# An adaptive-norm transformer layer on eight cores: token rows turned on TensorE, modulation by two engines, and the maxima's causal mask inside VectorE's maximum

## The chip, the cores and the metric

The kernel runs on the 8 cores of one Trainium2 chip. Each core computes the 256 of the 2,048 tokens whose number modulo 8 is the core's own; keys and values of all 2,048 tokens are computed on every core. The metric is the device time in microseconds of the slowest core.

## What is computed

```python
mod = (_silu(c) @ wmod)                      # c: 1 x 1024, wmod: 1024 x 6144
sa, ca, ga, sb, cb, gb = six rows of 1024
ga, gb = sign * max(|.|, 0.25)
h = layernorm(x) * (1 + ca) + sa             # x: 2048 x 1024
q, k, v = h @ Wq, h @ Wk, h @ Wv             # 32 query heads, 8 key/value heads of 32
q, k = rope(q), rope(k)
attn = softmax(where(causal, q k^T / sqrt(32), min))
x = x + ga * ((attn @ v) @ Wo)
h = layernorm(x) * (1 + cb) + sb
x = x + gb * (top-1 of 8 experts, low rank: up(weight * down(h)))
```

Everything is float32. The exactness comes from products of a leading and a remaining part: three products (leading by leading, leading by rest, rest by leading) stand for one.

## The kernel before

The five engines have an order of work each, written out by hand, with semaphores between them; nothing is planned by a program. The work has four stages.

*Start.* `c` is made into rows on all partitions (L905, L1397, L641). VectorE multiplies each 128 x 1024 piece of the turned modulation weights by them and sums (`modulate`, L759, one instruction and the reading of its accumulator). There are 48 such rows; 8 (the scale `ca`) give `scale_attn` (L910), by which ScalarE and VectorE split the keys' and values' weights (L575, L764); 8 more (the shift `sa`) give `bias_weights` (L929, L930), for the bias products (`bias_part`, L1204, and `bias_pick`, L1217). SP loads the rows into a ring of three buffers.

*Chunks.* The 2,048 tokens are four chunks of 512. For each, the turned `x` comes from memory in four quarters (`raw_ring`, by GpSimd's DMA queue, L1136); ScalarE copies the leading part (L585), GpSimd subtracts it (L1124). The token rows themselves come as well (L434, ring of three), for the layer norm's statistics on VectorE (`row_stats`, L788, L789; `norms`, L795 to L812), which TensorE turns (`turn_stats`, L1226, L1227). TensorE then makes the keys of a chunk (`keys`, 48 products of 512 columns), the values of its four tiles (`values`, 24 products of 256 columns each; L1233) and closes both with a product of statistics and bias (`finish_keys`, L1257; `finish_values`). VectorE multiplies keys by cosine and sine (`rope_products`, L850, L851), GpSimd combines (L1141, L1142), ScalarE takes the leading part (L621), VectorE the rest (L856), SP stores both. On VectorE the order in a chunk is: products, rows' statistics of the next chunk, rest of the rotation, modulation rows (6 a chunk, three of them at its end), `stat_rows` (L817 to L826), `scale_trig` (L841).

*Queries.* Four units of queries with Wq in eight quarters (`load_raw` of SP), then stacks of keys and queries are read back from memory (`load_keys`, `load_queries`).

*Heads.* Eight groups, 14 steps each. For each group TensorE makes 18 blocks of scores for the maxima (`max_unit`, L1327) in two banks. In a block with a diagonal a second product adds the causal mask (L1330): identity by `mask_qk`, 256 columns in bf16. VectorE takes the maximum of a block (`take_max`, L872 for one piece, L876 for two). Twelve blocks of a group have no diagonal, four end on one (512 keys), two hold two pieces of 256 keys, each a diagonal. Then come scores (L1347, L1351), exponentials (ScalarE, L707), sums (GpSimd, L1190) and products with the values (L1370). Blocks of the next groups stand between the steps (`MAX_AFTER`). Three modulation rows stand at steps 8 to 10 of the first group (`MOD_STEPS`). The projection with Wo (L1453) and the second half of the layer follow.

## Time and profile before

| what | us |
|---|---|
| median of 3 runs | 467.81 (467.19 to 473.75) |
| the profiled execution, its own time | 465.13 |
| its span on core 1, the slowest | 463.3 |
| TensorE busy, share of the span | 374.9 (81%) |
| VectorE | 310.1 (67%) |
| GpSimd | 202.6 (44%) |
| ScalarE | 161.2 (35%) |
| moved by DMA | 75.50 MB, mean 163 GB/s |

The profile is of one execution on its slowest core. In its rows PE is TensorE's products, PEld its weight loads, DVE is VectorE, ACT ScalarE, POOL GpSimd and SP the queue of most DMAs; a q behind the name is the engine's issuing side. L is a line of the kernel. The granted clock of TensorE is 1.00 at 2.4 GHz and 0.50 at 1.2 GHz. "Idle before" is the time in which the engine stood still ahead of the instruction, with what released it.

### The profile page before, as it was taken

The numbers are of one execution on the slowest core, as the hardware profiler recorded it, in microseconds if no ns is written. First come the engines' busy times: TensorE is split into PE (matmuls) and PEld (weight loads), VectorE is DVE, ScalarE is ACT, GpSimd is POOL, SyncE is SP. The second block draws the span as 40 slices with busy tenths as digits, with TensorE's granted clock in tenths as the row PEclk, the third lists the DMA queues.
The fourth block names the chain that finished last, engine by engine and source line by source line (L and its number), as shares of the span: only waits on it lengthen the run. The fifth ranks groups of instructions, "written<-read, shape, count | busy, mean of one in ns | idle before, by whom it ended". The sixth has DMA issues, their size and how long they took to land.

```text
span 463.3 us, 8371 instructions; the slowest of 8 cores (455.3 to 463.3 us)
## 1 busy us (share of the span) xinstructions
PE 374.9 (81%) x3369; PEld 267.0 (58%) x3369; DVE 310.1 (67%) x545; ACT 161.2 (35%) x273; POOL 202.6 (44%) x141
## 2 busy tenths in 40 slices
PE   3029444799939996999687987999999999989976
PEld 3028402678817962878364755565666656657864
DVE  2676643999759976967656678767676767610385
ACT  2141302052133052061411253555555555453221
POOL 1415600175327250252110086759586866886200
PEclk9999855699967998799987798999999999999998
DMA  7999996688878847679694214631505051010202
GB/s 172 294 298 301 260 278 186 220 290 251 220 262 243 269 153 265 180 226 286 175 266 106 92 46 97 195 87 64 150 2 149 12 139 48 4 48 0 93 0 91
DMA packets 29798, 75.50 MB, mean 163 GB/s; under 512 B 3632, under 2 KB 13120, under 8 KB 28864
## 3 DMA queue, kind: packets, MB, share of 16 engines
q1 hardware_dynamic: 27024, 65.02, 45.9%
q0 software_dynamic: 2736, 9.96, 8.9%
q8 instruction: 26, 0.43, 0.4%
q14 instruction: 12, 0.10, 0.1%
HBM read 67.59 MB, written 7.35 MB: 162 GB/s over the span
## 4 chain that ended last, share of the span: by engine, by line
PE 38%; DVE 10%; DMA 10%; POOL 4%; issue 3%; ACT 1%; SPq 1%; DVEq 0%; POOLq 0%; ACTq 0%
PE psum_banks L1327 10%; PE psum_banks L1370 7%; PE psum_banks L1347 7%; PE psum_banks L1453 5%; DMA raw_ring<-in_wq 4%; DVE products L759 3%; DMA q_stack<-q_split 2%; POOL prob_sums L1190 2%; DVE part_max L872 2%; PE psum_banks L1385 2%; DMA x_rows<-in_x_rows 2%; PE psum_banks L1330 2%; PE psum_banks L1233 1%; PE psum_banks L1351 1%; DMA wmod_ring<-in_wmod_t 1%
## 5 line engine op out<-in xcount | busy, mean ns | idle before, releaser
L872 DVE TENSOR_REDUCE part_max<-psum_banks 128x1 f32<-128x512 f32 x128 | 86.3, 686 | 35.8 <-PE psum_banks L1327 22.1
L707 ACT ACTIVATE probs<-psum_banks 128x1024 f32<-128x1024 f32 (+6 forms) x112 | 74.7, 686 | 93.8 <-PE psum_banks L1351 87.4
L759 DVE CUSTOM_DVE_ANT_0 products<-wmod_ring,c_rows 128x1024 f32<-128x1024 f32 x48 | 78.0, 1624 | 31.4 <-DMA wmod_ring<-in_wmod_t 27.1
L1327 PE MATMUL psum_banks<-k_stack,q_by_sub 96*128 96x512 f32 (+1 forms) x160 | 72.9, 473 | 14.3 <-DVE part_max L872 9.4
L1190 POOL TENSOR_TENSOR prob_sums<-prob_sums,probs 128x896 f32<-128x896 f32 (+4 forms) x40 | 76.1, 1903 | 6.0 <-POOL prob_sums L1190 0.4
L1233 PE MATMUL psum_banks<-split_ring,w_kv 128*128 128x512 f32 x192 | 49.7, 419 | 23.2 <-DVE w_kv L764 23.2
L1141 POOL TENSOR_TENSOR rotated<-c_wide 128x256 f32<-128x256 f32 x12 | 13.6, 1134 | 123.7 <-DVE c_wide L851 96.2
L1124 POOL TENSOR_TENSOR split_ring<-raw_ring,split_ring 128x1024 fp32r<-128x1024 f32 x16 | 40.4, 2526 | 49.7 <-ACT split_ring L585 49.6
L1347 PE MATMUL psum_banks<-q_stack,k_stack 97*128 97x512 f32 (+4 forms) x192 | 57.2, 365 | 2.0 <-ACT probs L707 2.0
L1233 PEld LDWEIGHTS psum_banks<-split_ring,w_kv 128*128 128x128 f32 x192 | 38.5, 204 | 33.0 <-issue 24.3
L1233 PE MATMUL psum_banks<-w_kv,split_ring 128*128 128x256 f32 x384 | 53.1, 298 | 0.0
L1233 PEld LDWEIGHTS psum_banks<-w_kv,split_ring 128*128 128x128 f32 x384 | 50.3, 204 | 3.7 <-issue 2.4
L1327 PEld LDWEIGHTS psum_banks<-k_stack,q_by_sub 96*128 96x128 f32 x160 | 32.1, 203 | 28.5 <-DVE part_max L872 20.0
L1370 PE MATMUL psum_banks<-probs,v_all 128*32 128x256 f32 (+15 forms) x1024 | 41.7, 286 | 0.0
L1347 PEld LDWEIGHTS psum_banks<-q_stack,k_stack 97*128 97x128 f32 x192 | 35.0, 194 | 9.7 <-issue 4.1
L888 DVE RECIPROCAL o_rec<-psum_banks 128x64 f32<-128x64 f32 x32 | 15.8, 526 | 26.3 <-PE psum_banks L1390 26.3
L621 ACT ACTIVATE rotated_hi<-rotated 128x512 fp32r<-128x512 f32 x12 | 7.6, 631 | 70.5 <-POOL rotated L1142 70.5
L1233 PE MATMUL psum_banks<-x_own,split_ring 128*128 128x256 f32 x192 | 30.3, 312 | 0.0
L1370 PEld LDWEIGHTS psum_banks<-probs,v_all 128*32 128x32 f32 x1024 | 23.1, 109 | 11.2 <-ACT probs L707 4.3
L1233 PEld LDWEIGHTS psum_banks<-x_own,split_ring 128*128 128x128 f32 x192 | 27.4, 213 | 3.4 <-issue 2.8
L1351 PE MATMUL psum_banks<-masks_bf 128*128 128x32 bf16 (+1 forms) x192 | 26.7, 191 | 0.0
L585 ACT ACTIVATE split_ring<-raw_ring 128x1024 fp32r<-128x1024 f32 x16 | 16.6, 1057 | 24.8 <-DMA raw_ring<-in_x_t 24.8
(144 smaller groups left out, 517.2 us busy)
## 6 DMA issues: line engine op xcount, KB each, us to landing
wmod_ring<-in_wmod_t SPq DMA_DIRECT2D x48, 512.0 KB, 7.2
raw_ring<-in_x_t POOLq DMA_DIRECT2D x16, 512.0 KB, 8.0
x_rows<-in_x_rows SPq DMA_DIRECT2D x16, 512.0 KB, 10.4
k_stack<-k_split SPq DMA_DIRECT2D x8, 512.0 KB, 5.3
wo_raw<-in_wo SPq DMA_DIRECT2D x8, 512.0 KB, 6.0
raw_ring<-in_wq SPq DMA_DIRECT2D x5, 512.0 KB, 7.4
v_all<-in_wkv SPq DMA_DIRECT2D x4, 512.0 KB, 10.6
trig<-in_trig SPq DMA_DIRECT2D x8, 256.0 KB, 8.5
```

The costliest lines, as they stand in the source:

```text
L585: nc.scalar.activation(split[:, q % SPLIT_RING, 0], raw[:, q % RAW_RING], ACT.Copy).then_inc(hi_done, 1)
L707: nc.scalar.activation(dst, src, ACT.Exp, scale=SCORE_SCALE).then_inc(prob_ready, 1)
L759: nc.vector.tensor_tensor_reduce(junk[:], wm[:, i % MOD_RING], c_bc[:], 1.0, 0.0, ALU.mult, ALU.add, accum_out=mod[:, m:m + 1]).then_inc(w ...
L872: ins = nc.vector.tensor_reduce(part_max[:, s, key:key + 1], bank, op=ALU.max, axis=AX.X)
L1124: nc.gpsimd.tensor_tensor(split[:, q % SPLIT_RING, 1], raw[:, q % RAW_RING], split[:, q % SPLIT_RING, 0].bitcast(F32), ALU.subtract).then_ ...
L1190: nc.gpsimd.tensor_tensor(acc[:, :, kb * OWNB:], first, tile(kb), ALU.add).then_inc(sum_added, 1)
L1233: last = nc.tensor.matmul(dst, lhs(l, kt), rhs(r, kt), start=first and i == 0, stop=False)
L1327: last = nc.tensor.matmul(bank[:, col:col + n], q_sub[g % 2][:, s], ks[v][0:STACK, key:key + n], start=True, stop=not diagonal)
L1347: nc.tensor.matmul(dst, ks[v][:, kb * P:(kb + 1) * P], qs[v][:, j:j + per_bank, OWN - w:], start=True, stop=False)
L1351: last = nc.tensor.matmul(dst, ident_b, mask, start=False, stop=True)
L1370: last = nc.tensor.matmul(psum[j * HD:(j + 1) * HD, bank, OWN - w:OWN], v_all[:, kb, g * HD:(g + 1) * HD], probs[:, t % NP, at + j * w:at ...
L1453: last = nc.tensor.matmul(psum[:, PROJ_BANK[t] + half], l[:, g, rows], r[:, g, cols], start=g == 0 and i == 0, stop=g == KVH - 1 and i == 2)
```

## The change

The turned `x` is no longer loaded. TensorE turns the token rows, which the ring (now of five) holds anyway, four transposes of 128 x 128 a column tile (`turn_rows_of`), into banks 6 and 7 by turns; ScalarE copies the leading part from there (`x_hi`), VectorE subtracts it (`x_lo`), GpSimd's subtraction is gone. For chunks 1 to 3 three pairs of column tiles are turned between the value tiles of the chunk before, and the last pair after the first two column tiles of the chunk's keys.

The scale and the shift are made on TensorE: weights in four pieces of 2 MB (`w_first`), a product with `c` in 32 columns (`first_row_product`), a copy of the row by VectorE, and four one-column products a piece that sum and turn it (`first_columns`). The other 32 rows stay on VectorE: 8 a chunk, two before the last turned tiles and six at the chunk's end, the last 8 while the queries' weights are split; none is left for the heads. Their ring has two buffers, and their loads go through GpSimd's queue behind its two rotations of a chunk. `c` is spread to all partitions through memory.

The mask products of the maxima are gone. VectorE adds the mask and takes the maximum in one instruction for each piece with a diagonal, and writes the sum back into the bank; a two-piece block takes two instructions.

```diff
-MOD_ORDER = [part * KT + kt for part in (CA, SA, GA, GB, SB, CB) for kt in range(KT)]
...
-MOD_PER_CHUNK = 6
-MOD_RING = 3
...
+MOD_ORDER = [part * KT + kt for part in (GA, GB, SB, CB) for kt in range(KT)]
+MODS = len(MOD_ORDER)
+MOD_GATES = 2 * KT
+MOD_PER_CHUNK = MODS // 4
+MOD_RING = 2
...
-RAW_RING, NAT_RING, SPLIT_RING = 3, 3, 6
+RAW_RING, NAT_RING, SPLIT_RING = 3, 5, 6
...
+            def load_first(m):
+                wait_past(sp, row_made, m - 1)
+                sp.dma_start(w_first[:, m % 2], io["wmod_first"][m]).then_inc(first_in[m % 2], 16)
 
             def load_rows(t):
                 wait_past(sp, nat_used, t - NAT_RING + 1)
+                wait_past(sp, x_turned, ((t - NAT_RING) // TPC + 1) * KT)
                 sp.dma_start(x_nat[:, t % NAT_RING], io["x_rows"][t * P:(t + 1) * P, :]).then_inc(nat_in[t % NAT_RING], 16)
...
+                load_rows(t)
+            sp.dma_start(small[:], io["consts"][:, P:]).then_inc(const_in, 16)
+            sp.dma_start(masks[:], io["masks"]).then_inc(const_in, 16)
+            load_first(0)
+            load_first(1)
+            for j in range(QPI):
                 src = io["wkv"][j * KPQ * P:(j + 1) * KPQ * P, :]
                 sp.dma_start(wkv_raw[:, j * KPQ:(j + 1) * KPQ], src.rearrange("(k p) n -> p k n", p=P)).then_inc(wkv_in[j], 16)
-            sp.dma_start(small[:], io["consts"][:, P:]).then_inc(const_in, 16)
-            sp.dma_start(masks[:], io["masks"]).then_inc(const_in, 16)
-            for t in range(TPC):
-                load_mods(2)
+            load_first(2)
+            load_first(3)
+            for t in range(TPC, TPC + NAT_RING):
                 load_rows(t)
+            sp.wait_ge(column_made, FIRST_ROWS)
             load_trig(0)
             load_trig(1)
...
+            def x_hi(n, kt):
+
+                i = n * KT + kt
+                q, k = divmod(i, KPQ)
+                act.wait_ge(x_turned, i + 1)
+                if q >= SPLIT_RING and k == 0:
+
+                    act.wait_ge(ring_free, q - SPLIT_RING + 1)
+                    act.wait_ge(own_done, q - SPLIT_RING + 1)
+                nc.scalar.activation(split_tile(q, 0, k), psum[:, TURN_BANK[k]], ACT.Copy).then_inc(x_hi_done, 1)
...
+                    x_hi(n + 1, 1)
                 rope_hi(2 * n + 1)
                 if n + 1 < NCH:
+                    x_hi(n + 1, 2)
+                    x_hi(n + 1, 3)
                     root(n + 1)
                 values_out(n, 0)
                 if n + 1 == NCH:
                     copy_bias(1)
-                split_hi((n + 1) * QPI + 2)
-                split_hi((n + 1) * QPI + 3)
-                values_out(n, 1)
-                if n + 1 == NCH:
+                    split_hi(XQ + 2)
+                    split_hi(XQ + 3)
+                    values_out(n, 1)
                     bias_leading(1)
+                    split_hi(XQ + QPI)
...
+            def x_lo(n, kt):
+
+                i = n * KT + kt
+                q, k = divmod(i, KPQ)
+                dve.wait_ge(x_hi_done, i + 1)
+                nc.vector.tensor_tensor(split_tile(q, 1, k), psum[:, TURN_BANK[k]], split_tile(q, 0, k).bitcast(F32),
+                                        ALU.subtract).then_inc(xlo_done, 1)
...
-                    ins = nc.vector.tensor_reduce(part_max[:, s, key:key + 1], bank, op=ALU.max, axis=AX.X)
-                else:
-                    cells = [s * CELLS + s // 2 for s, *_ in pieces]
-                    dst = part_max[:].rearrange("p s e -> p (s e)")[:, cells[0]:cells[1] + 1:cells[1] - cells[0]]
-                    ins = nc.vector.tensor_reduce(dst, bank.rearrange("p (e k) -> p e k", e=2), op=ALU.max, axis=AX.X)
+                for s, key, n, col, diagonal in pieces:
+                    cell = part_max[:, s, key // (2 * SUBKEYS):key // (2 * SUBKEYS) + 1]
+                    if diagonal:
+                        ins = nc.vector.tensor_tensor_reduce(bank[:, col:col + n], bank[:, col:col + n], mask_qk[:, 2 * SUBKEYS - n:], 1.0, LOWEST,
+                                                             ALU.add, ALU.max, accum_out=cell)
+                    else:
+                        ins = nc.vector.tensor_reduce(cell, bank, op=ALU.max, axis=AX.X)
...
+            def copy_row(m):
+                dve.wait_ge(row_made, m + 1)
+                nc.vector.tensor_copy(first_row[:, m % 2], psum[:, 2 + m % 2]).then_inc(row_copied, 1)
+
+            def columns_of(m):
+                return psum[:, 2, m % 2 * (KT // 2):(m % 2 + 1) * (KT // 2)]
+
+            for m in range(2):
+                copy_row(m)
+            dve.wait_ge(column_made, 2)
+            for m in range(2):
+                nc.vector.tensor_scalar_add(ca1[:, m * (KT // 2):(m + 1) * (KT // 2)], columns_of(m), 1.0).then_inc(ca_ready, 1)
...
+                    x_lo(n + 1, 0)
+                    x_lo(n + 1, 1)
+                    rope_lo(2 * n)
                     row_stats(tile + 2)
-                    rope_lo(2 * n)
-                    more_modulation(1)
+                    x_lo(n + 1, 2)
+                    x_lo(n + 1, 3)
                     row_stats(tile + 3)
                     norms(n + 1)
+                    x_lo(n + 1, 4)
+                    x_lo(n + 1, 5)
                     rope_lo(2 * n + 1)
                     more_modulation(2)
+                    x_lo(n + 1, 6)
+                    x_lo(n + 1, 7)
                     stat_rows(n + 1)
                     scale_trig(2 * n + 2)
                     scale_trig(2 * n + 3)
-                    more_modulation(MOD_PER_CHUNK - 3)
...
-                if t in MOD_STEPS:
-                    more_modulation(1)
-                if t == MOD_STEPS[-1] + 1:
+                if t == LAST_POST + 1:
...
+            def load_mod(i):
+                wait_past(pool, wm_used, i - MOD_RING + 1)
+                m = MOD_ORDER[i]
+                pool.dma_start(wm[:, i % MOD_RING], io["wmod_t"][m * P:(m + 1) * P, :]).then_inc(wm_in[i % MOD_RING], 16)
...
                 rotate(2 * n)
                 rotate(2 * n + 1)
-                for q in range((n + 1) * QPI + 2, min(XQ, (n + 2) * QPI + 2)):
-                    split_lo(q)
-                if n == NCH - 2:
-                    pool.wait_ge(xlo_done, XQ)
-                    load_raw(XQ + RAW_RING - 1)
+                for i in range(n * MOD_PER_CHUNK + MOD_RING, min(MODS, (n + 1) * MOD_PER_CHUNK + MOD_RING)):
...
+            def turn_rows_of(n, kts):
+
+                for kt in kts:
+                    i = n * KT + kt
+                    if kt == 0:
+                        for t in range(n * TPC, (n + 1) * TPC):
+                            pe.wait_ge(nat_in[t % NAT_RING], 16 * (t // NAT_RING + 1))
+                    wait_past(pe, xlo_done, i - len(TURN_BANK) + 1)
+                    for j in range(TPC):
+                        src = x_nat[:, (n * TPC + j) % NAT_RING, kt * P:(kt + 1) * P]
+                        last = nc.tensor.transpose(psum[:, TURN_BANK[kt % KPQ], j * P:(j + 1) * P], src, ident[:])
+                    last.then_inc(x_turned, 1)
+
...
                     last = nc.tensor.matmul(bank[:, col:col + n], q_sub[g % 2][:, s], ks[v][0:STACK, key:key + n],
-                                            start=True, stop=not diagonal)
-                    if diagonal:
...
+            def first_row_product(m):
+                pe.wait_ge(first_in[m % 2], 16 * (m // 2 + 1))
+                for kk in range(KT):
+                    at = kk % 4 * HD
+                    last = nc.tensor.matmul(psum[at:at + HD, 2 + m % 2], c_pad[:, kk], w_first[:, m % 2, kk], start=kk < 4, stop=kk >= KT - 4)
+                last.then_inc(row_made, 1)
+
+            def first_columns(m):
+                pe.wait_ge(row_copied, m + 1)
+                for i in range(KT // 2):
+                    at = m % 2 * (KT // 2) + i
+                    last = nc.tensor.matmul(psum[:, 2, at:at + 1], first_row[:, m % 2, i * P:(i + 1) * P], ones[:, 0:1], start=True, stop=True)
+                last.then_inc(column_made, 1)
...
+            turn_stats(0)
+            pe.wait_ge(c_pad_ready, 1)
+            first_row_product(0)
+            first_row_product(1)
+            pe.wait_ge(zeros_ready, 2)
+            first_columns(0)
+            first_columns(1)
             keys(0)
+            pe.wait_ge(ca_ready, 2)
+            first_row_product(2)
+            first_row_product(3)
+            first_columns(2)
+            first_columns(3)
+            pe.wait_ge(shift_ready, 2)
             values(0, 0)
-            values(0, 1)
             pe.wait_ge(modl_ready, 1)
-            pe.wait_ge(cbc_ready, 1)
             for kt in range(KT):
...
+                    more = n + 1 < NCH
+                    if more and j:
+                        turn_rows_of(n + 1, (2 * j - 2, 2 * j - 1))
```

## Rows read from the trace of the kernel before

**Rows 1.** The cores, span and mean granted TensorE clock

```profile
core 1: 463.3 us, clock 0.915
```

**Rows 2.** Busy us (and count) of PE, PEld, DVE, ACT, POOL by stage; clock, DMA share, GB/s

```profile
0.00:28.60 28.60, 3.79 (x16) 3.49 (x16) 14.48 (x19) 4.63 (x5) 8.78 (x13) 1.00 0.86 244
...
51.60:86.00 34.40, 12.19 (x39) 4.32 (x39) 19.51 (x46) 5.91 (x14) 4.59 (x4) 0.55 0.83 244
86.00:117.00 31.00, 31.00 (x179) 26.03 (x179) 29.28 (x49) 9.13 (x20) 16.51 (x12) 0.95 0.80 238
117.00:153.80 36.80, 28.85 (x147) 22.25 (x146) 28.72 (x48) 9.01 (x20) 15.84 (x12) 0.81 0.80 234
...
262.40:431.60 169.20, 159.63 (x2276) 104.97 (x2276) 104.75 (x180) 89.57 (x134) 120.83 (x73) 0.99 0.28 77
```

**Rows 3.** Timeline of the start: start us, us, engine, line, operation

```profile
28.65 0.17 DVE L910 TENSOR_SCALAR scale_attn<-modulation 128x8 f32<-128x8 f32 x1
...
63.85 3.64 PE L1204 MATMUL psum_banks<-v_all,bias_weights 128*32 128x512 f32 x16 [12.28 <-DVE bias_weights L930]
...
84.37 1.22 PE L1257 MATMUL psum_banks<-stat_stack,bias_stack 6*128 6x512 f32 x2 [5.12 <-DVE stat_stack L821]
```

**Rows 4.** Timeline, VectorE's rotary products of chunks 0, 1 and 3

```profile
85.97 0.68 DVE L850 TENSOR_TENSOR c_wide<-psum_banks,trig_scaled 128x512 f32<-128x512 f32 x1
86.57 0.68 DVE L851 TENSOR_TENSOR c_wide<-psum_banks,trig_scaled 128x512 f32<-128x512 f32 x1
...
116.98 0.68 DVE L850 TENSOR_TENSOR c_wide<-psum_banks,trig_scaled 128x512 f32<-128x512 f32 x1
...
187.01 0.69 DVE L850 TENSOR_TENSOR c_wide<-psum_banks,trig_scaled 128x512 f32<-128x512 f32 x1 [0.38 <-issue]
```

**Rows 5.** Groups by line: busy us, mean ns of one, idle before and releaser

```profile
L872 DVE TENSOR_REDUCE part_max<-psum_banks 128x1 f32<-128x512 f32 x128 | 86.3, 686 | 35.8 <-PE psum_banks L1327 22.1 <-PE psum_banks L1330 11.6
...
L1330 PE MATMUL psum_banks<-masks_bf 128*128 128x256 bf16 x64 | 18.7, 301 | 0.0
```

**Rows 6.** Timeline of single instructions: modulation rows, turned statistics, transposes

```profile
78.00 1.23 DVE L759 CUSTOM_DVE_ANT_0 products<-wmod_ring,c_rows 128x1024 f32<-128x1024 f32 x1 [3.86 <-DMA wmod_ring<-in_wmod_t]
...
79.38 1.23 DVE L759 CUSTOM_DVE_ANT_0 products<-wmod_ring,c_rows 128x1024 f32<-128x1024 f32 x1
...
135.92 0.79 PE L1226 MATMUL psum_banks<-identity,rstd_wide 128*128 128x128 f32 x2 [7.95 <-DVE rstd_wide L812]
...
138.55 3.66 DVE L759 CUSTOM_DVE_ANT_0 products<-wmod_ring,c_rows 128x1024 f32<-128x1024 f32 x1
...
445.27 1.03 PE L1488 MATMUL psum_banks<-identity,x_normed 128*128 128x128 f32 x8
...
451.58 1.97 PE L1488 MATMUL psum_banks<-identity,x_normed 128*128 128x128 f32 x8 [2.22 <-DVE x_normed L1075]
```

**Rows 7.** DMA issues: out, in, queue, count, KB each, median us to landing

```profile
raw_ring<-in_x_t POOLq DMA_DIRECT2D x16, 512.0 KB, 8.0
...
wo_raw<-in_wo SPq DMA_DIRECT2D x8, 512.0 KB, 6.0
```

**Rows 8.** The chain of waits before the heads: start us, us, what

```profile
196.49 5.43 DMA wmod_ring<-in_wmod_t
```

**Rows 9.** The same chain in the heads

```profile
269.25 0.97 PE psum_banks L1370 x16
...
277.48 1.62 DVE products L759
...
279.63 2.08 DVE products L759
...
293.89 0.97 PE psum_banks L1370 x16
...
314.43 0.97 PE psum_banks L1370 x16
...
349.19 0.13 PE psum_banks L1330
```

More of the change, by code:

```diff
@@ L1578 @@
     x = a["L0_attn_x"].reshape(T, D)
+    parts = a["L0_wmod"].reshape(P, KT, 6, 2, CH)
     shared = {
@@ L1585 @@
         "c": a["L0_c"],
-        "wmod_t": a["L0_wmod"].reshape(P, KT, 6 * D).transpose(2, 1, 0).reshape(6 * D, D),
+        "wmod_t": a["L0_wmod"].T,
+        "wmod_first": np.stack([parts[:, :, part, half] for part in FIRST_PARTS for half in range(2)]),
     }
```

258 lines of the change are left out of this document (119 added, 139 removed).

## The prediction

> **What bounds the kernel now.** I read in this order: the cores, the busy time by stage, the timeline of the start, the timeline around each start of a chunk's rotary step, the groups of instructions, the transfers, and the chain of waits over the heads. The profile is that of the slowest core, core 1 [rows 1]. Its span is 463.3 us and the profiled execution took 465.1, so 1.8 us lie outside the span; the median of the runs, 467.8, is 2.7 us above that execution, and I add this 2.7 at the end. The stages [rows 2] say that TensorE is nearly always busy from 262.4 to 431.6 us (159.6 of 169.2 us), that it idles most from 51.6 to 86 us (12.2 of 34.4 us, granted clock 0.55), and that in a chunk (31.0 and 36.8 us are the lengths of the first two) both TensorE and VectorE work for 28.7 to 31 us. So before the heads the end is set by whichever of the two in-order engines is late; in the heads by TensorE.
>
> The start [rows 3]: the attention scale exists at 28.65 us, the shift's rows only at 63.8, when TensorE takes up the bias, and the first keys are finished at 84.4. VectorE's rotary products start at 85.97, 116.98 and, three chunks later, 187.01 [rows 4]: 101.0 us for three chunks, 33.7 each.
>
> **Part 1, the start.** Before: 16 modulation rows on VectorE, then weights, bias, statistics. After: 2.1 MB of token rows first, then 4 MB of weights for the scale, 2 MB of keys' weights, 4 MB for the shift. The stretch from 0 to 28.6 us moved 244 GB/s [rows 2], 7 MB; at that rate the scale's weights (6.2 MB with what is ahead of them) are in at about 26 us and the shift's (12.3 MB) at 50, at a tenth more at 46. TensorE's order is now turning (32 transposes, 8 in 1.97 us at the half clock [rows 6], so 8 us, but each pair waits for ScalarE and VectorE, 0.6 us each, so some 1.3 us a column tile: 12 to 23 us), then the statistics, which wait for the norms (to about 28, +5 at the half clock = 33), then two row products of 8 matmuls each. Their nearest row is the 3.64 us bias product at the half clock [rows 3], half that at the full one: 37 to 40. Copy, columns and scale add 2: scale ready at 40 to 41 instead of 28.65. Keys from 43 to 56, two more products and columns to 62.5, values of one tile to 67, bias parts, copies and the pick 7: rotary products at 74.3 instead of 85.97. **Term: -11.7.** Bounds: -19 if every product runs at the full clock and none waits for its bytes; 0 if the bytes come as late as the rows do now. One value tile (3.1 us) that was done here moves into chunk 0, where TensorE is not the limit (below).
>
> **Part 2, a chunk.** TensorE gains 32 transposes, 8 in 1.03 us at the full clock [rows 6], 4.1 us, so 33 us of work. GpSimd loses its subtractions; with them goes what they cost VectorE (a modulation row beside one took 3.66 us instead of 1.23 [rows 6]). VectorE gains 8 subtractions at 0.6 us, the step from one such instruction to the next [rows 4], 4.9 us. ScalarE's 8 copies of 0.6 replace 4 of 1.06. In sums VectorE has 29 us a chunk, under TensorE's 33. But it works in order, and I follow the order from the start T of the rotary products: products, a row's statistics, products after the rotation on GpSimd (T+2.9, as 85.97 to 88.9 now), statistics (5.3), two subtractions (6.5), rest of the rotation (7.1), statistics (8.3). ScalarE's copy of tiles 2 and 3 stands behind its rotary copy, which waits for the second rotation: 10.5; subtractions to 11.8, statistics and norms to 15.8, tiles 4 and 5 (behind TensorE's third and fourth value tile) to 17.7, two modulation rows to 21, tiles 6 and 7 to 24, then a wait until TensorE has the statistics turned (25.6) and ScalarE has copied them (26.3), statistic rows to 27.9, tables to 29.2. TensorE waits in between for some 10 us, and after such a wait it worked at the half clock (four pairs of statistics from 135.92, after 7.95 us of idleness, at 0.79 us a pair [rows 6]): about 2 us. So **31 us** for all but the last six modulation rows.
>
> Those six are the crux. A row costs 1.38 us (78.00 to 79.38 [rows 6]), six in sequence 8.3. But the ring has two buffers instead of three and the loads come from GpSimd's queue, each when the row two before it is used. With L from the end of a row to the start of the next one in its buffer, six rows take 5.5 + 2 L. A 512 KB load took 8.0 us (median) from GpSimd's queue in the busy stretches, and 6.0 (Wo, from SP's queue) in the heads with the engines 28% busy [rows 7]; the one on the chain at 196.49 took 5.43 [rows 8]. The token rows of the next chunk land before this block starts, so I take it for the light case, 5.2, and 0.2 of semaphores: L 5.4, block 16.3. Bounds: 8.3 (a load is never late) and 21.9 (L 8.2). **A chunk then is 31 + 16.3 = 47.3 us; three are 141.9 against 101.0. Term: +40.9.** Behind the waiting rows stand the next rotary products, and behind these GpSimd's rotation, ScalarE's copies of turned rows (in order behind the rotary copy) and TensorE, which stops at the third column tile of the next turning.
>
> The trace shows 5.4 to 8.0 us for such a load [rows 7, 8]. The Trainium skill, "DMA: Bandwidth & Descriptors", section "Anatomy of one DMA", fits a load from GpSimd's queue as 2.0 us plus its bytes at 436 GB/s. For 512 KB this is an estimate of 3.2 us by that page, and the sum would be 12 us lower, 479. The rows of this case are all longer, so the sum doesn't use it.
>
> **Part 3, from 187 to the heads.** No turning here, and TensorE comes 14 us ahead. VectorE's modulation row between the two rotary remainders now waits for a load that GpSimd issues only after its second rotation: 7 us later than now for that row, some 3 us for what follows; SP's first key load also waits for all 32 rows. Against it, three query weight quarters are loaded a chunk early. **Term: +3** (bounds -5, as TensorE is ahead, and +8, the second wait in full).
>
> **Part 4, the heads.** Three modulation rows leave head 0: 1.62 and 2.08 us on the chain, and the first head took 24.6 us from its first value step (269.25 to 293.89) where the next took 20.5 (to 314.43) [rows 9]. **Term: -4.1** (bounds 0 and -4.1). The masks: 8 products a head leave TensorE, 64 in all [rows 5], 0.13 us each on the chain [rows 9]; of 256 columns the next weight load comes bare, so 0.1. Some 46 of them lie in the heads: **-4.5** (bounds -6.5 and +3). VectorE's 18 maxima of 0.69 us a head [rows 5] become 12 such, 4 with mask on 512 and 4 on 256 elements. Their instruction isn't in the trace on PSUM; the modulation's sibling takes 1.23 for 1,024 elements plus 0.08 for its sum [rows 6], the reduction 0.69 for 512 [rows 5]. I take 0.77 and 0.50: +1 us a head on an engine 62% busy [rows 2]; above, 1.23 each.
>
> **Sum:** 465.1 - 11.7 + 40.9 + 3 - 4.1 - 4.5 = 488.7; with 2.7 for the median **491 us**, slower. Its own range is 478 to 504 (L from 4.5 to 6.5, start from -16 to -6).
>
> **Rivals.**
> - A, loads keep pace (17%): the ring's loads land before VectorE wants them. Then a block is 8.3 and a chunk 39.3, +16.9: with +1 in part 3, 466 us, no measurable change. For it: the engines are nearly free in the block. Against it: no load in rows 7 or 8 is near the 1.4 us it would need.
> - B, TensorE paces the chunks (10%): this is the faster side. VectorE's busy sum, 29, is under TensorE's 33. If its waits inside a chunk fall into TensorE's own work, from the point where its chain is under 33 us a chunk, three chunks take 99.3: -1.7, part 3 nothing, 446 us. Against it: both the block and the inner waits would have to vanish.
> - C, the start gives nothing (17%): 4 MB of weights in 2 MB pieces arrive after the turned rows' own chain, and the row products begin late. Part 1 is 0, the rest stands: 503 us.
> - D, the masked maximum is as long as the sibling's 1,024-element row (6%): +4.9 us a head on VectorE, which then holds TensorE by 2 us a head: 13 + 4.5 more, 508 us.
>
> **Numbers.** 50% stands with the forecast. A measurement tells about 2% (9.4 us) from no change. Faster needs B: 0.10. Within 2%: A and a little of the forecast's lower tail, 0.18. Slower: the rest, 0.72. The range runs from 460, which takes in A, to 508; B and the far end beyond D are left out, some 15%.
>
> **What would show it.** Right: rotary products at about 74, 121, 169 and 216 us; between the tables of a chunk and the next rotary products some 16 us with six modulation rows, of which two pairs wait for transfers; TensorE idle for some 10 us a chunk and at the half clock after it; no mask products in the maxima; heads of about 19.8 us with head 0 like the others. Wrong: loads from GpSimd's queue that land in 3 us, rotary products 33 us apart, or a scale that is ready before 35 us.

## The result and the profile after

The changed kernel takes 503.76 us (median of 4 runs, 499.67 to 505.4) beside 469.02 for the kernel before on the same chip: a ratio of 1.069, 95% interval 1.058 to 1.081. It is slower, as forecast, by 34.7 us where 23 were forecast; 503.76 lies inside the range of 460 to 508. In some executions of every kernel here the cores of one die or of both ran at a lower granted clock and longer; medians and ranges are of all executions, ratios only of the others. The profiled execution took 505.4 us. Its slowest core is again core 1, and all terms below are differences on it unless another core is named.

The cores of the changed kernel, span and mean granted TensorE clock (for [rows 1]):

```profile
core 1: 503.6 us, clock 0.881
core 2: 490.0 us, clock 0.908
```

Its busy time by stage, columns as in [rows 2] (busy us and count of PE, PEld, DVE, ACT, POOL; granted clock, DMA share, GB/s). The cuts are the starts of the rotary products, then the first value step and head 5:

```profile
69.65:123.98 54.33, 37.65 (x231) 31.80 (x229) 28.06 (x61) 9.23 (x24) 6.59 (x11) 0.85 0.57 168
123.98:168.53 44.55, 33.70 (x198) 28.60 (x198) 28.16 (x60) 9.35 (x24) 7.08 (x12) 0.88 0.50 163
168.53:213.19 44.66, 37.98 (x227) 31.17 (x227) 28.15 (x62) 11.74 (x28) 7.08 (x12) 0.89 0.41 127
213.19:301.30 88.11, 59.61 (x300) 44.20 (x301) 59.12 (x112) 20.31 (x32) 17.16 (x20) 0.81 0.54 158
```

VectorE works 28 us in a chunk, 29 before [rows 2], but a chunk is now 54.3 or 44.6 us long and the DMA engines are *less* busy than before (0.41 to 0.57 against 0.80). Nothing is full: something waits in turn. VectorE's timeline of the changed kernel in the second chunk, from the tables (L853) over the block of six modulation rows (L771) to the next rotary products (L862):

```profile
152.16 1.29 DVE L853 TENSOR_TENSOR trig_scaled<-trig,psum_banks 128x512 f32<-128x512 f32 x2
153.36 1.22 DVE L771 CUSTOM_DVE_ANT_0 wmod_ring<-wmod_ring,c_rows 128x1024 f32<-128x1024 f32 x1
...
154.76 1.23 DVE L771 CUSTOM_DVE_ANT_0 wmod_ring<-wmod_ring,c_rows 128x1024 f32<-128x1024 f32 x1 [0.17 <-DVE modulation L771]
...
159.75 1.22 DVE L771 CUSTOM_DVE_ANT_0 wmod_ring<-wmod_ring,c_rows 128x1024 f32<-128x1024 f32 x1 [3.75 <-DMA wmod_ring<-in_wmod_t]
...
161.20 1.23 DVE L771 CUSTOM_DVE_ANT_0 wmod_ring<-wmod_ring,c_rows 128x1024 f32<-128x1024 f32 x1 [0.22 <-DMA wmod_ring<-in_wmod_t]
...
165.28 1.23 DVE L771 CUSTOM_DVE_ANT_0 wmod_ring<-wmod_ring,c_rows 128x1024 f32<-128x1024 f32 x1 [2.85 <-DMA wmod_ring<-in_wmod_t]
...
167.38 1.23 DVE L771 CUSTOM_DVE_ANT_0 wmod_ring<-wmod_ring,c_rows 128x1024 f32<-128x1024 f32 x1 [0.87 <-DMA wmod_ring<-in_wmod_t]
...
168.53 0.69 DVE L862 TENSOR_TENSOR by_trig<-psum_banks,trig_scaled 128x512 f32<-128x512 f32 x1
```

Two rows are there, then two pairs are waited for: 15.2 us from 153.36 to 168.53, 15.4 in the third chunk. In the first chunk one row alone was waited for 13.75 us:

```profile
69.65 0.67 DVE L862 TENSOR_TENSOR by_trig<-psum_banks,trig_scaled 128x512 f32<-128x512 f32 x1
...
115.06 1.23 DVE L771 CUSTOM_DVE_ANT_0 wmod_ring<-wmod_ring,c_rows 128x1024 f32<-128x1024 f32 x1 [13.75 <-DMA wmod_ring<-in_wmod_t]
```

The chain of waits of the changed kernel in the heads (for [rows 9]; 16 products are a value step of a head):

```profile
303.52 0.97 PE psum_banks L1410 x16
...
333.69 0.97 PE psum_banks L1410 x16
...
353.47 0.97 PE psum_banks L1410 x16
```

The first head takes 30.2 us (24.6 before), the next 19.8 (20.5 before).

Across all eight cores I read these times from VectorE's timeline: the first rotary products, those of chunks 1 to 3, the last ones ahead of the heads, and the first and the last normalised head. Medians of the eight cores of each profiled execution, in us (all numbers of this table are differences of starts in those timelines):

```
kernel              start  chunk 0  chunk 1  chunk 2  to last rotary  to first head  7 heads
before               83.6     30.3     35.6     32.4            78.7           37.8    133.6
after                69.8     50.4     45.6     44.2            88.7           39.5    130.2
e1 mask alone        83.0     30.7     34.9     32.5            77.0           35.5    130.1
e2 mask undone       69.9     50.4     46.1     44.1            91.1           35.0    133.4
e3 block unloaded    70.0     36.0     37.1     37.6            91.1           39.5    130.2
e4 block out         70.0     30.8     31.6     33.4            89.2           41.4    130.3
e5 spread            70.0     37.3     40.9     34.5            98.2           39.9    130.2
e6 three buffers     70.2     46.3     41.5     40.7            82.2           38.3    130.2
e7 late addition     69.4     49.7     44.9     43.9            88.9           31.0    130.2
e8 wq later          69.7     44.8     49.5     43.8            87.8           39.2    130.2
e9 rotation first    69.6     50.0     45.4     44.0            84.4           37.9    130.1
e10 all of it        69.6     36.6     38.0     35.0            72.0           31.0    129.6
e11 early addition   69.8     37.6     38.1     34.7            71.2           39.8    130.2
```

The change gains 13.8 us at the start and 3.4 in seven heads, and loses 41.9 in three chunks, 10.0 up to the last rotary products and 1.7 in the first head: 36.4 in sum.

### The profile page after: what moved, and what is told of

Its sections match the earlier page's. It is cut to its first block, busy times and chain, and to the rows that moved or that the text cites. A ratio compares the mean times of both kernels' runs of the same rounds, so it can differ in the third digit from the quotient of the medians.

```text
span 503.6 us, 8729 instructions; the slowest of 8 cores (490.0 to 503.6 us)
## 1 busy us (share of the span) xinstructions
PE 400.2 (79%) x3513; PEld 291.8 (58%) x3513; DVE 292.0 (58%) x633; ACT 160.6 (32%) x288; POOL 160.7 (32%) x140
## 4 chain that ended last, share of the span: by engine, by line
PE 36%; DVE 9%; DMA 5%; issue 5%; POOL 4%; ACT 1%; SPq 0%; POOLq 0%; DVEq 0%; ACTq 0%
PE psum_banks L1369 10%; PE psum_banks L1410 7%; PE psum_banks L1387 6%; PE psum_banks L1514 5%; DMA wmod_ring<-in_wmod_t 2%; PE psum_banks L1425 2%; POOL prob_sums L1217 2%; PE psum_banks L1260 2%; DVE wmod_ring L771 2%; DVE part_max L896 2%; DMA k_split<-rotated_hi 1%; DVE split_ring L776 1%; DMA q_split<-rotated_lo 1%; POOL k_stack L1194 1%; PE psum_banks L1391 1%
## 5 line engine op out<-in xcount | busy, mean ns | idle before, releaser
L896 DVE TENSOR_REDUCE part_max<-psum_banks 128x1 f32<-128x512 f32 x96 | 65.5, 690 | 28.2 <-PE psum_banks L1369 26.5
L1162 POOL DMA_DIRECT2D wmod_ring<-in_wmod_t x32 | 17.0, 533 | 165.9 <-DVE modulation L771 126.2
L771 DVE CUSTOM_DVE_ANT_0 wmod_ring<-wmod_ring,c_rows 128x1024 f32<-128x1024 f32 x32 | 39.6, 1239 | 43.2 <-DMA wmod_ring<-in_wmod_t 42.3
L1276 PE MATMUL psum_banks<-identity,x_rows 128*128 128x128 f32 x128 | 23.5, 341 | 47.8 <-DVE split_ring L870 35.4
L1369 PEld LDWEIGHTS psum_banks<-k_stack,q_by_sub 96*128 96x128 f32 x160 | 31.8, 209 | 31.1 <-issue 12.8
L893 DVE CUSTOM_DVE_ANT_0 psum_banks<-psum_banks,masks_bf 128x512 f32<-128x512 f32 (+1 forms) x64 | 35.2, 570 | 24.4 <-PE psum_banks L1369 24.3
L1276 PEld LDWEIGHTS psum_banks<-identity,x_rows 128*128 128x128 f32 x128 | 18.4, 174 | 51.6 <-DVE split_ring L870 37.7
L1387 PEld LDWEIGHTS psum_banks<-q_stack,k_stack 97*128 97x128 f32 x192 | 37.7, 205 | 10.7 <-issue 4.0
L1410 PE MATMUL psum_banks<-probs,v_all 128*32 128x256 f32 (+15 forms) x1024 | 43.2, 295 | 0.0
L1260 PE MATMUL psum_banks<-x_own,split_ring 128*128 128x256 f32 x192 | 33.4, 333 | 6.3 <-DVE split_ring L776 6.3
L1260 PEld LDWEIGHTS psum_banks<-x_own,split_ring 128*128 128x128 f32 x192 | 31.1, 238 | 11.1 <-DVE split_ring L776 6.5
L1167 POOL TENSOR_TENSOR rotated<-by_trig 128x256 f32<-128x256 f32 x12 | 9.3, 776 | 85.1 <-DVE by_trig L863 65.9
```

The source lines that it names most:

```text
L771: nc.vector.tensor_tensor_reduce(wm[:, i % MOD_RING], wm[:, i % MOD_RING], c_bc[:], 1.0, 0.0, ALU.mult, ALU.add, accum_out=mod[:, m:m + 1] ...
L893: ins = nc.vector.tensor_tensor_reduce(bank[:, col:col + n], bank[:, col:col + n], mask_qk[:, 2 * SUBKEYS - n:], 1.0, LOWEST, ALU.add, ALU ...
L896: ins = nc.vector.tensor_reduce(cell, bank, op=ALU.max, axis=AX.X)
L1162: pool.dma_start(wm[:, i % MOD_RING], io["wmod_t"][m * P:(m + 1) * P, :]).then_inc(wm_in[i % MOD_RING], 16)
L1260: last = nc.tensor.matmul(dst, lhs(l, kt), rhs(r, kt), start=first and i == 0, stop=False)
L1276: last = nc.tensor.transpose(psum[:, TURN_BANK[kt % KPQ], j * P:(j + 1) * P], src, ident[:])
```

## The experiments

**The mask alone (e1) and the mask undone (e2).** e1 is the kernel before with the masked maximum:

```diff
-                    if diagonal:
-                        last = nc.tensor.matmul(bank[:, col + n - SUBKEYS:col + n], ident_b, mask_qk, start=False, stop=True)
...
+                        ins = nc.vector.tensor_tensor_reduce(bank[:, col:col + n], bank[:, col:col + n], mask_qk[:, 2 * SUBKEYS - n:], 1.0, LOWEST,
+                                                             ALU.add, ALU.max, accum_out=cell)
```

> The kernel before with the maxima's mask moved into VectorE's maximum and nothing else. Theory (the masks are a small gain, and the loss is all in the chunks): a head takes 19.8 us instead of 20.5, as in the changed kernel, and the whole is 4 to 6 us faster, ratio 0.987 to 0.992. Rival (the added length on VectorE holds TensorE): heads of 21 us or more, ratio 1.01 or above.

468.26 us, ratio 0.994 (0.988 to 0.999): some 3 us faster where 4 to 6 were expected. e2 is the changed kernel with the products back:

> The changed kernel with the mask products back on TensorE and the plain maxima on VectorE. Theory: 4 to 6 us slower than the changed kernel, ratio to before 1.08, heads of 20.5 us. Rival (the missing products let TensorE's clock fall in head 0 and that costs more than they did): not slower than the changed kernel, ratio 1.06 to 1.07, head 0 at the full clock.

505.37 us, ratio 1.081 (1.073 to 1.089), beside 503.76 for the changed kernel, 1.6 us more where 4 to 6 were expected. A steady head is 0.8 us shorter with the masked maximum, in both pairs and on every core (20.55 to 19.8, heads 4 and 5); seven heads gain 3.5 us (e1 beside before) and 3.2 (the changed kernel beside e2). In the changed kernel this gain is lost in the first head: to its end e2 took 34.9 to 36.5 us on all eight cores, the changed kernel 32.6 to 41.4, 4.5 more in the median. That is why e2 isn't slower by more than 2 us; e7 and e11 return to it. The forms of the masked maximum in the changed kernel (groups by line, forms apart) show that a masked maximum on 512 keys takes as long as the plain one (and 0.14 us to read its accumulator), one on 256 keys 0.45 us:

```profile
L896 DVE TENSOR_REDUCE part_max<-psum_banks 128x1 f32<-128x512 f32 x96 | 65.5, 690 | 28.2 <-PE psum_banks L1369 26.5
L893 DVE CUSTOM_DVE_ANT_0 psum_banks<-psum_banks,masks_bf 128x512 f32<-128x512 f32 x32 | 22.1, 691 | 14.0 <-PE psum_banks L1369 13.8
L893 DVE CUSTOM_DVE_ANT_0 psum_banks<-psum_banks,masks_bf 128x256 f32<-128x256 f32 x32 | 13.0, 449 | 10.4 <-PE psum_banks L1369 10.4
```

**The block's loads (e3) and the block (e4).** Of each chunk's eight modulation rows the last six are the block. e3 leaves out their 18 loads and keeps their work (those rows of the modulation are then computed from stale weights); e4 leaves those 18 rows out altogether.

```diff
+BLOCK = [i for i in range(24) if i % 8 >= 2]
...
             def load_mod(i):
+                if i in BLOCK:
+                    return
```

> The changed kernel without the loads of the six modulation rows at the end of chunks 0 to 2 (18 loads; VectorE still multiplies and sums, on what the buffers hold, so those parts of the modulation are not the reference's). Theory (the ring's round trip is the loss): the block takes 8.3 us instead of 15.3 (26.4 in chunk 0), rotary products 37 to 38 us apart, in all 28 to 34 us less than the changed kernel, some 472 us, ratio 1.0 to 1.02. Rival (TensorE's transposes set the pace of the chunks): rotary products still about 44 us apart, ratio 1.06 to 1.07.

475.29 us, ratio 1.017 (1.009 to 1.025).

> The changed kernel with the six modulation rows at the end of chunks 0 to 2 left out, loads and work (18 of 48 rows are not computed; their columns are zero). Theory: VectorE's chain is then 29 to 30 us and TensorE's 33 us of work take over, rotary products 33 to 35 us apart, 10 to 13 us less than the run without the loads, some 460 us, ratio 0.97 to 0.99. Rival (VectorE's waits for turned tiles inside a chunk are the pace): rotary products still 37 us apart or more, as without the loads.

462.47 us, ratio 0.985 (0.968 to 1.002). So 28.5 of the changed kernel's 503.8 us are waits for those 18 loads; the three chunks fall from 140.2 to 110.7. The 18 rows' work, 24.8 us at 1.38 each, gives back only 12.8 in the kernel and 14.9 in the chunks (31.9 us each), because then TensorE paces them. Busy time by stage of e4, core 1, chunk 1: every microsecond is TensorE's.

```profile
101.10:132.70 31.60, 31.60 (x199) 26.58 (x200) 20.94 (x47) 9.37 (x24) 3.93 (x6) 1.00 0.62 209
```

**The same loads, spread over the chunk (e5).**

```diff
                     row_stats(tile + 1)
+                    more_modulation(1 if n else 0)
...
                     row_stats(tile + 2)
+                    more_modulation(1)
...
                     norms(n + 1)
+                    more_modulation(1)
...
-                    more_modulation(2)
+                    more_modulation(1)
                     x_lo(n + 1, 6)
                     x_lo(n + 1, 7)
+                    more_modulation(2)
...
-                    more_modulation(MOD_PER_CHUNK - 2)
+                    more_modulation(MOD_PER_CHUNK - 6)
```

> The changed kernel with the same 32 late modulation rows, two buffers and all loads, but the eight rows of a chunk spread over it (one each after the second and third tile's statistics, after the norms and after the second rotation's rest, two in the 4.6 us in which VectorE waits for the statistics' leading part, two behind the tables) instead of six in a row behind the tables. Theory (a buffer's round trip of about 5.5 us bounds rows that stand in a row, and only those): most of the loss goes without a byte less: chunks of 34 to 37 us instead of 44.6, the rotary products about 35 us apart, TensorE's idle time in a chunk down from 10 us to 2 or 3, the kernel at 474 to 483 us against 503.8. Rival 1 (the loads are slow because the chip's memory or the queue is full, whatever the order): the rows wait at their new places and hold the rests that stand behind them; chunks of 42 us or more, 495 us or more. Rival 2 (rows in the middle of a chunk hold TensorE's rows): chunks of 39 to 42 us, about 490.

487.47 us, ratio 1.044 (1.035 to 1.053). The chunks did what the theory said: 37.3, 40.9 and 34.5 us with not a byte less, 27.5 us together. But 9.5 of it were lost behind them, and the expected 474 to 483 us was missed for that reason. VectorE's wait for a load behind GpSimd's second rotation is no longer than in the changed kernel (6.26 us on core 4, 7.67 there on core 1). What moved is the last modulation row: the edit leaves one row more behind the chunks, and it comes to stand behind the second query unit's rotation. SP's first load of keys (L464) waits for all 32 rows. The last row and that load in the changed kernel (core 1, whose last chunk starts at 213.19), then in e5 (core 4, 188.86):

```profile
256.13 1.22 DVE L771 CUSTOM_DVE_ANT_0 wmod_ring<-wmod_ring,c_rows 128x1024 f32<-128x1024 f32 x1
257.49 0.50 SPq L464 DMA_DIRECT2D k_stack<-k_split  x1
```

```profile
241.68 1.22 DVE L771 CUSTOM_DVE_ANT_0 wmod_ring<-wmod_ring,c_rows 128x1024 f32<-128x1024 f32 x1
243.04 0.50 SPq L464 DMA_DIRECT2D k_stack<-k_split  x1
```

From the last chunk's rotary products to that load the cores took 44.8 us in the median in the changed kernel and 54.2 in e5: 9.4 of the 9.5 us.

**Three buffers (e6).**

```diff
-MOD_RING = 2
+MOD_RING = 3
...
-RAW_RING, NAT_RING, SPLIT_RING = 3, 5, 6
+RAW_RING, NAT_RING, SPLIT_RING = 3, 4, 6
```

> The changed kernel with three buffers for the modulation rows instead of two, paid for with four buffers for the token rows instead of five; the order of the work is untouched. Theory (round trip): of the block's six rows three wait loaded instead of two, and the later ones come three to a round trip: a block of about 11 us instead of 15.3, chunks of 40 us instead of 44.6 and of 54; the kernel at 485 to 490 us. Rival (bandwidth bounds the loads: three in flight take half as long again as two): the block stays at 14 to 15 us and the kernel at 500 to 504. That token rows come later with four buffers would show as a wait of VectorE's statistics for a token row, which there is none of now.

488.04 us, ratio 1.044 (1.033 to 1.054), as the round trip has it. A third buffer shortened each kind of chunk (by 4.1, 4.1 and 3.5 us) and, unforeseen, the stretch behind them by 6.5: the last row is done earlier, and the first load of keys comes 6.7 us earlier (38.1 after the last chunk's start). Loads in threes landed in 5.4 us (median) where pairs took 4.7; the gain of one more in flight is larger than that.

**The feed-forward scale later (e7).**

```diff
+CB1_STEP = 11
...
-                if t == LAST_POST + 1:
+                if t == CB1_STEP:

                     dve.wait_ge(wm_used, MODS)
```

> The changed kernel with the wait for the last modulation row, the feed-forward scale's addition and the copy behind it moved from step 4 of head 0 back to step 11, where the kernel before had them. Theory A (the addition, 2.07 us beside GpSimd's sums instead of 0.15, holds two maxima, TensorE waits 2 us for them and then falls to half its clock for 18 us): head 0 loses its stall, its clock stays where it was, and head 0 takes 21 to 24 us instead of 30 on the cores that showed the dip: 494 to 499 us. Theory B (the clock of head 0 falls because of what stands before it, the thin stretch from 213 to 301 us, and the 2 us stall is chance beside it): the stall at step 4 goes but head 0 still takes 27 to 30 us on five or six of the eight cores, and the kernel stays at 500 to 504.

501.07 us (494.56 to 504.59), ratio 1.068 (1.053 to 1.082): a gain in the median of 2.7 us, not told apart from none by itself. The cores tell more. From the last rotary products to the first normalised head the changed kernel took 32.6 or 32.7 us on two cores and 38.3 to 41.4 on six; e7 took 31.0 on six, 37.4 and 41.9 on two, and the slowest core, 7, is one of these two. Busy time by stage of the changed kernel in its first two heads (core 1), then of e7 in its first head on core 1 (31.0), then on core 7 (41.9):

```profile
303.52:333.69 30.17, 28.18 (x283) 17.79 (x286) 16.58 (x36) 11.78 (x18) 16.24 (x9) 0.66 0.45 129
333.69:353.47 19.78, 18.74 (x281) 12.12 (x285) 15.04 (x35) 11.32 (x18) 14.06 (x10) 1.00 0.29 71
```

```profile
310.00:320.00 10.00, 10.00 (x181) 6.90 (x178) 7.69 (x16) 5.70 (x9) 6.44 (x5) 1.00 0.67 181
```

```profile
310.00:320.00 10.00, 10.00 (x92) 6.34 (x91) 5.22 (x13) 2.07 (x4) 3.77 (x3) 0.55 0.15 54
320.00:330.00 10.00, 10.00 (x128) 6.58 (x125) 3.53 (x6) 4.14 (x5) 2.41 (x2) 0.50 0.85 240
```

At 0.50 TensorE is busy all the time and does less: it runs at 1.2 GHz for ten microseconds and more while working without a gap. On e7's two cores the addition can't be the cause: it stood 19.0 us behind the last rotary products, and the clock had fallen at 2 us for some 3 us and again at 12.

**The query weights later (e8).** The first three of their loads behind the second chunk's stores instead of ahead of them.

```diff
-                if n == 1:
-                    for q in range(XQ, XQ + RAW_RING):
-                        load_raw(q)
...
                     load_rows(t)
+                if n == 1:
+                    for q in range(XQ, XQ + RAW_RING):
+                        load_raw(q)
```

> The changed kernel with the first three loads of the query weights (1.5 MB) issued by SyncE behind the second chunk's stores instead of ahead of them. Theory (the 13.75 us for which VectorE waited for one modulation row in the first chunk are the queueing of that row's 512 KB behind the 3.5 MB which SyncE had issued in the 10 us before it): the wait falls to 4 to 7 us, the first chunk from 54.3 to about 46 us, the kernel to 495 to 498 us; the same bytes then may cost the second chunk 1 to 3 us. Rival (four token rows and two tables are enough, or the first chunk's load is slow for its own reason, the other cores' traffic): the wait stays above 10 us and the kernel at 501 to 504.

505.67 us, ratio 1.079 (1.060 to 1.098), where 495 to 498 us was expected. The mechanism holds and the gain doesn't: chunk 0 fell by 5.6 us and chunk 1 rose by 3.9. (What SyncE had issued ahead of the late row was 4 MB and not 3.5: four token rows and three quarters of Wq of 512 KB each, two tables of 256 KB.) The long wait went with the 1.5 MB: on core 1 none in the first chunk is over 4.94 us, and the longest is now 7.66, in the second chunk at 154.2. Here, moving these bytes only chose which chunk waits.

**The rotation first (e9).**

```diff
+            rotate(2 * NCH)
             for i in range(BUFS):

                 wait_past(pool, stack_ones, i)
                 nc.gpsimd.memset(ks[i][STACK:STACK + 1].bitcast(F32), 1.0).then_inc(stack_ones, 1)
...
-            for p in range(2 * NCH, POSTS):
+            for p in range(2 * NCH + 1, POSTS):
```

> The changed kernel with GpSimd's first query rotation moved ahead of its three memsets of the stacks (5.5 us on the chain at 245.9 us); nothing else. Theory (the stretch between the last chunk and the heads is paced by GpSimd's single file: rows' loads, memsets, then the rotation that ScalarE and VectorE wait for): the stretch from the last chunk's rotary products to the last ones before the heads falls from about 89 us (median of the cores) to 83 to 85, the kernel to 497 to 500 us. Rival (the query weights' splitting, which waits 10 us for its load there, or the row whose load GpSimd issues last, ends later anyway): 88 us and 501 to 504.

500.71 us (495.44 to 506.91), ratio 1.066 (1.056 to 1.075). The stretch to the last rotary products fell by 4.3 us on the median core, as expected (the first load of keys came 4.1 earlier); the kernel's 3 us are in the expected direction, within what the runs scatter.

**All of it (e10).** e5's spreading with nine rows to a chunk, e6's buffers, e7 and e9, and the query weights' three loads one at a time; all 32 rows are now done before the query parts.

> Everything that the runs so far point to, on the changed kernel: three buffers for modulation rows and four for token rows, the rows spread over the chunks as in e5 but nine to a chunk, so that 26 of the 32 are done before the last chunk and all before the query parts, the query weights' first three loads one at a time over the first two chunks, GpSimd's first query rotation ahead of its memsets, the feed-forward scale at step 11. Theory, by the terms measured: rotary products first at 70 us, chunks of 36, 37 and 34 us (VectorE's and TensorE's own work, no row waited for over 2 us), so the last chunk starts at 177; 78 us to the last rotary products before the heads as in the kernel before, 31 to the first normalised head, 162 from there to the end, and some 8 us between the typical core and the slowest: 450 to 460 us, under both kernels. Rival 1 (the memory: 9 rows of 512 KB, 4 token rows and the query weights in 36 us are more than a core gets beside seven others): chunks of 40 us and more, rows waited for at most places, 465 to 475. Rival 2 (part of the 89 us to the heads is not the rows' but the new order's): that stretch stays above 85 us, 462 to 468.

Eight runs, 448.29 to 463.91 us, median 462.43; ratio to the kernel before 0.960 (0.954 to 0.966). The ratio rests on two of the eight, 448.3 and 450.4, at the lower edge of the expected 450 to 460; five others took 461.9 to 463.9. Even their median is under the 468.2 of the kernel before on the same chip: e10 beats both kernels. The chunks took 36.6, 38.0 and 35.0 us (36, 37 and 34 expected), the stretch behind them 72.0 (78 expected): its first load of keys comes 25.6 us after the last chunk's start. Busy time by stage of e10, core 1, its last chunk, and the groups by line and the DMA issues of its page:

```profile
145.70:179.50 33.80, 32.19 (x186) 25.51 (x187) 29.34 (x64) 11.69 (x28) 7.99 (x14) 0.95 0.65 209
```

```profile
L773 DVE CUSTOM_DVE_ANT_0 wmod_ring<-wmod_ring,c_rows 128x1024 f32<-128x1024 f32 x32 | 40.5, 1265 | 10.9 <-DMA wmod_ring<-in_wmod_t 7.7
...
wmod_ring<-in_wmod_t POOLq DMA_DIRECT2D x32, 512.0 KB, 6.5
```

and the same two lines of the changed kernel's page:

```profile
L771 DVE CUSTOM_DVE_ANT_0 wmod_ring<-wmod_ring,c_rows 128x1024 f32<-128x1024 f32 x32 | 39.6, 1239 | 43.2 <-DMA wmod_ring<-in_wmod_t 42.3
...
wmod_ring<-in_wmod_t POOLq DMA_DIRECT2D x32, 512.0 KB, 4.7
```

A load takes 6.5 us instead of 4.7, and VectorE waits 10.9 us ahead of rows instead of 43.2. Whoever reads only the time of a load concludes the reverse of what happened.

**The early addition, put back in e10 (e11).** `CB1_STEP = 4`.

> The kernel of e10 with the feed-forward scale's addition back at step 4 of head 0, beside GpSimd's sums, as in the changed kernel; nothing else. In e10 all eight cores took 31.0 us from the last rotary products to the first normalised head. Theory A (the 2 us addition is what makes head 0's dip: it holds TensorE, and half the clock for some 15 us follows on most cores): 32.6 us on the cores without a dip and 38 to 41 on at least four of the eight, the kernel 6 to 10 us slower than e10's undisturbed runs of about 449, at 455 to 460. Rival (the dip came from the thin stretch ahead of the heads, which e10 shortened by 18 us on each core, and the addition costs its 2 us alone): 32.6 to 33 us on all cores and 450 to 452 us.

460.83 us, ratio 0.983 (0.973 to 0.993). The ratio rests on 457.68, 458.62 and 463.03, against e10's 448.3 and 450.4: some 9 us. To the first normalised head, e10 took 31.0 us on all eight cores, e11 32.6 on one, 35.3 on one and 38.4 to 41.9 on six. The rival, the thin stretch ahead of the heads, falls: it is as short here as in e10 (71.2 and 72.0 us). The place of one short VectorE instruction, with the one-column copy behind it, is worth some 9 us.

## Why the forecast held, and where it missed

The sign and the main cause, the ring's round trips, were right; the sizes of parts 1 and 3 were off, and part 4 had the wrong sign. The parts sum to +23.6 us as forecast and +40.3 as measured on core 1.

**Part 1, -11.7: -16.3** (69.65 against 85.97), the bound of 16 in its own range. The scale was ready at 37.07 us instead of 40 to 41.

**Part 2, +40.9: +42.5** (143.5 against 101.0), a sum that agrees better than its parts, by luck: two chunks were forecast 2.7 us too long and the first 7.0 too short. In the ordinary chunk the block took 15.2 and 15.4 us for 16.3 forecast, the rest 29.4 for 31, so 44.6 for 47.3. In the first chunk the forecast took the light case for a block around which SP had issued 4 MB in 12 us (four token rows, two tables, three quarters of Wq): 54.3 us. The rule "5.5 + 2 L" was right, with L 5.2 and 4.3 us in the second chunk for the 5.4 taken; that L is a constant of the stage wasn't. e3, e5 and e6 show the rule from three sides: without the loads, with the rows spread out, with a third buffer. Rival A is refuted by e3's 28.5 us, rival B by all chunks, rival C by part 1, rival D by the masked maximum's 0.69 and 0.45 us; but B named the next limit, which e4 reaches (31.60 of 31.60 us) and e10 comes near (32.19 of 33.80).

**Part 3, +3: +8.5** (84.6 us from the last chunk's products to the first scores, against 76.1), half a microsecond above its upper bound. The wait for a load behind GpSimd's second rotation came as forecast:

```profile
229.87 1.23 DVE L771 CUSTOM_DVE_ANT_0 wmod_ring<-wmod_ring,c_rows 128x1024 f32<-128x1024 f32 x1 [7.67 <-DMA wmod_ring<-in_wmod_t]
```

The other wait that the forecast named, SP's first load of keys behind all 32 rows, got no price of its own, and it is the one that counts. The load came 44.8 us after the last chunk's rotary products in the median core, 27.4 before. Where it moved, the stretch up to the last rotary products moved with it: by 9.4 and 9.5 us in e5, -6.7 and -6.5 in e6, -4.1 and -4.3 in e9, -19.2 and -16.7 in e10 (load first, then stretch). In e3 and e4, where the load moved by under 1 us, the stretch grew by 2.4 and 0.5, which shows how far the two agree.

One thing that makes the last row late was unseen, what stands behind the last loads on GpSimd: three memsets of 5.5 us ahead of the rotation that everyone waits for. Before, they ran at 203.16, with GpSimd idle for 8.40 us behind them. The chain of waits of the changed kernel:

```profile
239.23 6.07 issue
...
245.88 1.81 POOL k_stack L1194
...
249.63 1.78 POOL k_stack L1194
...
251.49 0.72 POOL rotated L1167
```

e9 took 4.3 us of this away by order alone.

**Part 4, -8.6: +5.6** (205.8 against 200.2 from the first scores to the end). This step failed. The mask's part was right for the steady heads: 0.76 us a head less, and the masked maximum at 0.69 and 0.45 us beside the 0.77 and 0.50 taken; over seven heads it gave 3.4 us in the median core, but only 0.7 on core 1, whose stretch behind the heads was also 1.6 us longer. The rows' part, -4.1, was about right too: to the first normalised head e7 and e10 took 31.0 us where there was no dip, and e1, which has the rows there and a dip of some 3 us behind them, 35.5 in the median. "Head 0 like the others" was wrong: it took 30.2 us. The forecast counted the three modulation rows that leave it, and not the addition that the same edit moves from step 11 to step 4, an instruction of 0.15 us before. At its new place GpSimd is adding sums. Timeline of the changed kernel:

```profile
305.84 2.37 POOL L1217 TENSOR_TENSOR prob_sums<-prob_sums,probs 128x896 f32<-128x896 f32 x1
306.17 2.07 DVE L1073 TENSOR_SCALAR scale_ffn<-modulation 128x8 f32<-128x8 f32 x1
...
308.22 0.68 DVE L896 TENSOR_REDUCE part_max<-psum_banks 128x1 f32<-128x512 f32 x1
...
308.95 0.50 PE L1369 MATMUL psum_banks<-k_stack,q_by_sub 96*128 96x512 f32 x1 [1.25 <-DVE part_max L896]
```

Eight columns take 2.07 us: GpSimd's addition, begun first, ends at 308.21 and the instruction at 308.24. The maximum behind it comes late, TensorE waits for the bank, and on six of the eight cores the granted clock is 0.50 within 6 us. The Trainium skill, "SBUF — State Buffer", section "SBUF: two separate sides", says that VectorE in a two-port mode and GpSimd take turns on one pair of ports, and the loser blocks until the other's instruction ends; the end at the same moment agrees, though no row tells in which mode VectorE's instruction ran. Between e10 and e11 nothing differs but the place of this instruction, with the waits and the one-column copy around it, and 31.0 us on eight cores stand against 35.3 to 41.9 on seven and 32.6 on one. That the early addition makes the first head slow is shown: 1.6 us on the cores without a dip, and on most cores a dip that costs 3 to 9 us more.

How long the dip lasts is not explained. With the mask products on TensorE (e2) the same 2.07 us and a 1.13 us wait of TensorE stand at that place. The clock, read in steps of 2 us, falls to 0.50 there as well, on all eight cores, but for some 3 to 7 us instead of 14 to 20, and no core took over 36.5. The masks' absence alone isn't it either: e1 has none and a 1.8 us wait in its first head, and on five of its cores the clock was at 0.50 for some 3 us. Why the clock falls so long after so small a gap, why the dip is shorter with the mask products, and why not every core shows it (with the early addition 32.6 us on one or two cores of most runs; with the late one a dip on two of e7's eight), stays open; no run tells more of it.

The forecast weighed, from the Trainium skill's "DMA: Bandwidth & Descriptors", section "Anatomy of one DMA", a load of 3.2 us as an estimate and 479 us for the kernel. The trace doesn't agree: 4.7 us median in the changed kernel, 6.5 in e10, and up to 16 beside the 4 MB of the first chunk (issued at 99.13, used at 115.06).

## What to carry to other kernels

What a ring costs depends on its depth and on where its users stand: here six rows in a line behind a ring of two cost two round trips, and the same rows some 4 us apart cost almost nothing (27.5 of the 28.5 us came back), though each load takes longer. Before adding a buffer or cutting bytes, look at where the consumer stands and what else waits in the producer's single file.

A wait for the last item of a list hides in another engine's order: one row moved behind the last chunk held SP's first load of keys and cost 9.5 us. An edit that moves work moves the small instructions tied to it as well. Ask of each what the other engine does at the new place, above all where TensorE has no slack.

## What the runs showed of the hardware

- A VectorE instruction on 128 x 8 elements took 2.07 us beside GpSimd's additions and ended 0.03 us after one of them; it took 0.95 at another step of them (e7), 0.15 in the kernel before.
- Granted clock 0.50 for 10 us and more in a stretch where TensorE was busy 10.00 of 10.00 us (e7, core 7). In the first head such a dip cost 6 to 9 us in the changed kernel and 6 to 11 in e7, and the cores of one execution differ in it.
- 512 KB loads of one queue landed in 4.7 us (median) in pairs and, in e10, in 6.5 in threes with the last chunk at 209 GB/s; the latency rose as the kernel's time fell.
